# A convolution pipeline on one core: the pointwise product three steps behind the first convolution instead of two

## The chip, the cores and the metric

The kernel runs on one core of a Trainium2 chip. The time is that of the device for one launch, in microseconds (us). The kernel before took 2635.43 us, the median of 3 runs (2634.55 to 2638.87). The engines are PE (TensorE; its weight loads are PEld), DVE (VectorE), ACT (ScalarE), POOL (GpSimd) and SP (SyncE, which only issues DMAs here). ACT issues DMAs too. TensorE's clock has two levels, 1.2 and 2.4 GHz; the profile gives the granted clock as a share of the full one.

## The reference, cut to what matters

A small vision tower: a tokenizer of convolutions, one attention layer and one soft mixture of experts, each with a residual and a layer norm. Only the tokenizer is touched. On 64 images of 3 x 112 x 112:

```python
x = gelu(bn(conv(x, w0, 1, 1), s0, b0))            # 3 -> 12 channels, 3x3
# the 112x112 picture is cut in 7 x 7 regions of 16 x 16; each has depthwise and pointwise weights of its own
y = gelu(bn(conv(xr, wdw, 1, 1, groups=G * G * C), sdw, bdw))   # depthwise 3x3
y = bn(conv(y, wpw, 1, 0, groups=G * G), spw, bpw)              # pointwise 12 -> 12
x = gelu(y + xr)
x = gelu(bn(conv(x, w1, 4, 0), s1, b1))            # 4x4, stride 4
x = gelu(bn(conv(x, w2, 2, 0), s2, b2))            # 2x2, stride 2
x = bn(conv(x, w3, 2, 0), s3, b3)                  # 2x2, stride 2: 49 tokens of 192
```

All of it is in float32.

## The kernel before, in words

`conv_phase` works through the 49 regions r, in 7 grid rows gy of 7 columns g (r = 7 gy + g), all 64 images at once. A tile of a region is three planes t of 128 partitions x 512. The work is software-pipelined in steps; every engine runs the same loop over the steps in an order written out by hand, and engines meet only at semaphores.

In step s TensorE does, in this order: the first convolution of region s (`first_conv`, L633 and L635), at some steps the second and third convolution of a finished grid row (L714, L723), the depthwise product of region s-1 (`depthwise`, L655), the pointwise product of region s-2 (`pointwise`, L671), and at some steps a strided convolution (`strided_conv`, L695). `strided_at` says at which: columns 0 to 3 of row gy (group 0) at step 7 gy + 6, columns 4 to 6 (group 1) at step 7 gy + 9, the last at `LAST_STEP`.

Between these products the data goes so:

- VectorE casts and splits the image part of the region (`split`), builds the weights of depthwise and pointwise product (`depthwise_matrices`, `pointwise_matrices`), adds product, bias and residual (`add`, L568, counted by `pw_add`) and writes the tokens.
- ScalarE applies the gelus: `first_gelu` (L276) into G, which has two slots (r % 2); `depthwise_gelu` (L283) into D, two slots as well (the second lies in Y1, so the profile calls it Y); `last_gelu` (L294) within GQ; `strided_gelu` (L302); `second_gelu` (L307).
- The partitions must be reordered for the pointwise product, and DMAs do it: `move_residual` (L316, on ScalarE's queue, four DMAs of 192 KB) copies G to GQ; SyncE (L237, four DMAs of 192 KB) copies D to DQ, two slots, after `dw_act` says that the gelu of r is done and `pw_mm` that the product of r-2, which read the same slot, is done. Between these, SyncE issues the image loads of the next grid row (L208, L211, L214), three per step in six of seven steps.

What a step waits for: the pointwise product of r waits for the DMA into DQ of r (`dq`). `first_gelu` of r waits until the copy of region r-2 has left its slot of G (`gx`), `depthwise_gelu` of r until D of r-2 has been copied (`dq`), `add` of r until the residual of r is in GQ (`gx`). `move_residual` also waits until the strided convolution of the grid row above has read the part of GQ that it overwrites (`c1_mm`).

PSUM: first convolution, depthwise, pointwise and strided product take two sets of three banks in turn (`bank_sets`), so each job waits until the job two before it has been read: that is what the waits on `c0_act`, `dw_act`, `pw_add` and `c1_act` at the head of each job are.

After the last step come attention (from about 861 us) and the experts, which hold no changed line.

Of the kernel before, what the change touches and what calls it, by code (L numbers as in the profile page):

```python
# [22 lines left out]
GRID = 7  # L23
# [4 lines left out]
REGIONS = GRID * GRID  # L28
# [8 lines left out]
KS = KLO + KX  # L37
XW = SIDE + 2
GW = RS + 2
LAST_STEP = REGIONS + 1  # L40
NREG = HALF * RS
Q = RS // 4
SLOT = 64
# [4 lines left out]

def strided_at(step):

    found = [(gy, 0) for gy in range(GRID) if step == GRID * gy + 6]
    return found + [(gy, 1) for gy in range(GRID) if step == min(GRID * gy + 9, LAST_STEP)]


def bank_sets():

    order = []
    for step in range(LAST_STEP + 1):
        if step < REGIONS:
            order.append(("c0", step))  # L60
        if 1 <= step <= REGIONS:
            order.append(("dw", step - 1))
        if step >= 2:
            order.append(("pw", step - 2))
        order += [("c1", x) for x in strided_at(step)]
    return {job: 3 * (n % 2) for n, job in enumerate(order)}

# [5 lines left out]
def conv_phase(nc, a, XT, Y1, ident):  # L73

    x = a["x"]
    with ExitStack() as ctx:
# [167 lines left out]
        def _(act):  # L244
# [41 lines left out]
            def last_gelu(r):  # L286
                g = r % GRID
                for t in range(3):
                    act.wait_ge(pw_add, 3 * r + t + 1)
                    if g:  # L290
                        act.wait_ge(g3, 3 * r)
                    src = residual(g, t).rearrange("p b (x k) -> p k b x", k=4)
                    dst = GQ[:, g, NREG * t:NREG * t + NREG].rearrange("p (k b x) -> p k b x", k=4, b=HALF)
                    act.activation(dst, src, ACT.Gelu).then_inc(g3, 1)  # L294
# [23 lines left out]

            for step in range(LAST_STEP + 1):
                if step < REGIONS:  # L320
                    first_gelu(step)
                if step >= 10 and step % GRID == 3:
                    second_gelu(step // GRID - 1)
                if 1 <= step <= REGIONS:
                    depthwise_gelu(step - 1)
                if step < REGIONS:
                    move_residual(step)
                if step >= 2:
                    last_gelu(step - 2)
                for gy, k in strided_at(step):  # L330
                    strided_gelu(gy, k)
            second_gelu(GRID - 1)

        @block.gpsimd
# [58 lines left out]
        def _(dve):  # L393
# [178 lines left out]
            for step in range(LAST_STEP + 1):  # L572
                if step + 1 < REGIONS:
                    split(step + 1)
                if step < REGIONS:
                    depthwise_matrices(step)
                if 1 <= step <= REGIONS:
                    pointwise_matrices(step - 1)
                if step >= 2:
                    add(step - 2)  # L580
                if step >= 11 and step % GRID == 4:
                    tokens(step // GRID - 1)
            tokens(GRID - 1)

# [1 line left out]
        def _(pe):  # L586
# [34 lines left out]
            def first_conv(r):  # L621
                base = BANKS["c0", r]
                pe.wait_ge(x_split, r + 1)
                if r < 3:
                    wait(pe, c0_act, 3 * r)
                if strided_at(r - 1):
                    pe.wait_ge(pw_add, 3 * (r - 2))
                else:
                    wait(pe, dw_act, 3 * (r - 1))
                taps = [(pw, px, kx) for kx in range(3) for pw, px in ((0, 0), (0, 1), (1, 0))]  # L630
                for n, (pw, px, kx) in enumerate(taps):
                    for h, rows in enumerate(XR):
                        mm(ps[:, base + h, :], W0[rows, pw, kx, :], XS[rows, r % 2, px, :, kx:kx + RS], start=(n == 0), stop=(n == 8))  # L633
                for n, (pw, px, kx) in enumerate(taps):
                    ins = mm(ps[:, base + 2, :], W0B[:, pw, kx, :], XS[:, r % 2, px, :, kx:kx + RS], start=(n == 0), stop=(n == 8))  # L635
                ins.then_inc(c0_mm, 1)

            def depthwise(r):
                base = BANKS["dw", r]
                pe.wait_ge(wd_ok, r + 1)  # L640
                pe.wait_ge(c0_act, 3 * (r + 1))
                if r == 1:
                    pe.wait_ge(dw_act, 3)
                for gy, k in strided_at(r):
                    pe.wait_ge(c1_act, 8 * gy + 4 * (k + 1))
                wait(pe, pw_add, 3 * (r - 1) if r == REGIONS - 1 or not strided_at(r) else 0)
                for kx in (1, 0, 2):
                    lo, hi = max(0, 1 - kx), min(RS, RS + 1 - kx)
                    for q in range(4):
                        of = slice(32 * q, 32 * q + 32)  # L650
                        for t in range(3):
                            to = 32 * ((q + TURN[t]) % 4)
                            out = ps[to:to + 32, base + t, :].rearrange("p (b x) -> p b x", x=RS)[:, :, lo:hi]
                            v = G[of, r % 2, :, t, lo + kx - 1:hi + kx - 1]
                            ins = mm(out, WD[of, r % 2, t, kx, :], v, start=(kx == 1), stop=(kx == 2))  # L655
                ins.then_inc(dw_mm, 1)

            def pointwise(r):
                base = BANKS["pw", r]
                pe.wait_ge(wp_ok, r + 1)  # L660
                pe.wait_ge(c0_act, 3 * min(r + 3, REGIONS))
                if r == REGIONS - 2:
                    pe.wait_ge(c1_act, 8 * GRID - 4)
                if r == REGIONS - 1:
                    pe.wait_ge(dw_act, 3 * REGIONS)
                pe.wait_ge(dq[r % 2], 64 * (r // 2 + 1))

                def blocks(src, to, w, start, stop):
                    for q in range(4):
                        m, of = slice(32 * q, 32 * q + 32), 32 * ((q + to) % 4)  # L670
                        ins = mm(ps[of:of + 32, base + to, :], WP[m, r % 2, w, :], DQ[m, r % 2, NREG * src:NREG * src + NREG],  # L671
                                 start=start, stop=stop)
                    return ins

                blocks(2, 2, 6, True, False)
                blocks(0, 0, 0, True, False)
                blocks(1, 1, 1, True, False)
                blocks(0, 2, 4, False, False)
                blocks(2, 0, 2, False, True).then_inc(pw_mm, 1)
                blocks(2, 1, 3, False, True).then_inc(pw_mm, 1)  # L680
                blocks(1, 2, 5, False, True).then_inc(pw_mm, 1)

            def strided_conv(gy, k):
                lo, hi = GROUPS[k]
                wait(pe, c3_dve, 4 * gy)
                pe.wait_ge(dw_act, 3 * min(GRID * gy + (6, 9)[k], REGIONS))
                pe.wait_ge(g3, 3 * (gy * GRID + hi))

                def part(kx, rest, start, stop):
                    for q in range(4):  # L690
                        for h in range(2):
                            m = 32 * ((q + (2 if rest else h)) % 4)
                            at = NREG * (2 if rest else h) + P * kx
                            w = W1[m:m + 32, 1 + h if rest else 0, kx, :]
                            ins = mm(ps[64 * h:64 * h + 64, strided_banks(gy, k)[q], 0:P * (hi - lo)], w, GQ[m:m + 32, lo:hi, at:at + P],  # L695
                                     start=start, stop=stop)
                    return ins

                for kx in range(4):
                    ins = part(kx, 0, kx == 0, False)  # L700
                ins.then_inc(c1_half, 1)
                pe.wait_ge(c1_half, 2 * gy + k + 1)
                for kx in range(4):
                    ins = part(kx, 1, False, kx == 3)
                ins.then_inc(c1_mm, 1)
# [20 lines left out]

            for step in range(LAST_STEP + 1):
                if step < REGIONS:
                    first_conv(step)
                if step >= 10 and step % GRID == 3:  # L730
                    second_conv(step // GRID - 1)
                if step >= 11 and step % GRID == 4:
                    third_conv(step // GRID - 1)
                if 1 <= step <= REGIONS:
                    depthwise(step - 1)
                if step >= 2:
                    pointwise(step - 2)
                for gy, k in strided_at(step):
                    strided_conv(gy, k)
            second_conv(GRID - 1)  # L740
# [939 lines left out]
```

## Time and profile before

| | |
|---|---|
| the profiled execution's own time | 2636.61 us |
| its span, first to last instruction | 2634.9 us, mean granted clock 0.952 |
| median of the runs | 2635.43 us |
| convolution stage | 67 us (first convolution) to 860 us (end of the third) |
| busy over the whole span | PE 2355.2, DVE 1302.2, ACT 1151.7, POOL 138.2 us |
| DMA over the whole span | 99.85 MB, nearly all in the convolution stage |
| DMA sizes, per issue | G to GQ 192 KB, D to DQ 192 KB, images 224, 14 and 14 KB |

The profile's page cuts the span in 40 slices; in each line a digit is the busy share in tenths:

```
PE   2898999899997874189999999999999999999998
PEclk9899999999998885599999999999999999999999
DMA  5888889987874000400000000000000000000000
```

The first 13 slices of 66 us are the convolution stage. TensorE is busy nine tenths there, and the 16 DMA engines are busy eight to nine tenths, which they are nowhere else.

### The profile page before, as it was taken

The numbers are of one execution on the slowest core, as the hardware profiler recorded it, in microseconds if no ns is written. First come the engines' busy times: TensorE is split into PE (matmuls) and PEld (weight loads), VectorE is DVE, ScalarE is ACT, GpSimd is POOL, SyncE is SP. The second block draws the span as 40 slices with busy tenths as digits, with TensorE's granted clock in tenths as the row PEclk, the third lists the DMA queues.
The fourth block names the chain that finished last, engine by engine and source line by source line (L and its number), as shares of the span: only waits on it lengthen the run. The fifth ranks groups of instructions, "written<-read, shape, count | busy, mean of one in ns | idle before, by whom it ended". The sixth has DMA issues, their size and how long they took to land.

```text
span 2634.9 us, 54100 instructions
## 1 busy us (share of the span) xinstructions
PE 2355.2 (89%) x20387; PEld 1560.1 (59%) x20387; DVE 1302.2 (49%) x3188; ACT 1151.7 (44%) x1701; POOL 138.2 (5%) x241
## 2 busy tenths in 40 slices
PE   2898999898997874189999999999999999999998
PEld 1444444444553443167777777777777777777776
DVE  5343343333431235455555555555555555555554
ACT  0355454544543220244544545445454444544444
POOL 3000000000000000200000000000000000000000
PEclk9899999999998885599999999999999999999999
DMA  5888889987874000400000000000000000000000
GB/s 27 109 124 117 113 119 121 119 120 102 118 106 73 0 0 0 106 1 4 1 1 2 1 2 1 1 2 1 2 1 1 2 1 2 1 2 1 1 2 3
DMA packets 67605, 99.85 MB, mean 38 GB/s; under 512 B 45873, under 2 KB 53586, under 8 KB 67487
## 3 DMA queue, kind: packets, MB, share of 16 engines
q1 hardware_dynamic: 47256, 59.32, 16.4%
q10 hardware_dynamic: 20233, 38.86, 10.3%
q8 instruction: 88, 1.44, 0.3%
q14 instruction: 28, 0.23, 0.1%
HBM read 18.58 MB, written 2.41 MB: 8 GB/s over the span
## 4 chain that ended last, share of the span: by engine, by line
PE 48%; ACT 6%; issue 2%; DVE 1%; SPq 0%; DMA 0%; ACTq 0%; POOL 0%; POOLq 0%; DVEq 0%
PE psf L1429 12%; PE psf L1419 11%; PE psf L1462 9%; PE psf L1443 7%; PE psf L1454 3%; PE psf L1435 2%; ACT L1518 2%; ACT L1513 2%; ACT C L1510 1%; PE psf L1459 1%; PE psf L1468 1%; ACT HF L1518 1%; PE psf L1471 1%; DVE ZT L1614 1%; SPq L1329 0%
## 5 line engine op out<-in xcount | busy, mean ns | idle before, releaser
L1518 ACT ACTIVATE HF<-psf 128x768 f32<-128x768 f32 x512 | 387.1, 808 | 258.2 <-PE psf L1419 257.7
L1429 PE MATMUL psf<-HF,CT 128*64 128x384 f32 x2048 | 386.8, 499 | 0.6 <-DVE YT L1584 0.6
L1419 PE MATMUL psf<-R,FD 64*128 64x384 f32 x3072 | 339.1, 352 | 7.8 <-ACT HF L1518 7.8
L568 DVE SCALAR_TENSOR_TENSOR GQ<-ps,TQB,GQ 128x512 f32<-128x512 f32 x147 | 101.7, 746 | 468.4 <-PE ps L671 421.6
L1462 PE MATMUL psf<-FW,YT 128*128 128x384 f32 (+1 forms) x1280 | 291.8, 357 | 1.8 <-DVE LT L1600 1.8
L1443 PE MATMUL psf<-FW,ZT 128*128 128x192 f32 x1536 | 291.9, 325 | 0.7 <-DVE ZT L1614 0.7
L1462 PEld LDWEIGHTS psf<-FW,YT 128*128 128x128 f32 (+1 forms) x1280 | 211.1, 188 | 135.0 <-issue 133.0
L1419 PEld LDWEIGHTS psf<-R,FD 64*128 64x128 f32 x3072 | 256.7, 185 | 53.0 <-issue 37.1
L1443 PEld LDWEIGHTS psf<-FW,ZT 128*128 128x128 f32 x1536 | 259.0, 189 | 2.7 <-issue 1.8
L1611 DVE COPY ZS<-psf 128x384 f32<-128x384 f32 x256 | 142.7, 557 | 237.7 <-PE psf L1429 236.4
L1575 DVE TENSOR_TENSOR R<-psf,R 128x384 fp32r<-128x384 f32 x256 | 142.8, 558 | 235.8 <-ACT R L1504 235.8
L1504 ACT ACTIVATE R<-psf 128x384 fp32r<-128x384 f32 x256 | 125.8, 492 | 295.7 <-PE psf L1462 295.7
L671 PE MATMUL ps<-DQ,WP 32*32 32x512 f32 x2744 | 169.3, 691 | 72.5 <-DMA DQ<-Y 37.1
L294 ACT ACTIVATE GQ<-GQ 128x512 f32<-128x512 f32 x147 | 157.3, 1135 | 141.1 <-DVE GQ L568 141.1
L1429 PEld LDWEIGHTS psf<-HF,CT 128*64 128x64 f32 x2048 | 124.3, 136 | 156.5 <-issue 156.4
L1614 DVE COPY ZT<-psf 128x384 f32<-128x384 f32 x256 | 142.5, 557 | 56.3 <-PE psf L1435 37.7
L671 PEld LDWEIGHTS ps<-DQ,WP 32*32 32x32 f32 x2744 | 74.8, 112 | 147.9 <-issue 136.9
L655 PE MATMUL ps<-G,WD 32*32 32x480 f32 (+1 forms) x3528 | 153.6, 581 | 2.8 <-ACT Y L302 2.8
L276 ACT ACTIVATE G<-ps,b0v 128x512 f32<-128x512 f32 x147 | 90.4, 685 | 112.5 <-PE ps L635 112.5
L633 PE MATMUL ps<-XS,W 54*128 54x512 f32 x882 | 132.1, 443 | 7.8 <-ACT G L276 3.4
L633 PEld LDWEIGHTS ps<-XS,W 54*128 54x128 f32 x882 | 85.3, 197 | 75.0 <-issue 52.4
L635 PE MATMUL ps<-XS,W0B 118*128 118x512 f32 x441 | 128.5, 438 | 0.0
(251 smaller groups left out, 2648.8 us busy)
## 6 DMA issues: line engine op xcount, KB each, us to landing
GQ<-G ACTq DMA_DIRECT2D x196, 192.0 KB, 5.9
DQ<-D SPq DMA_DIRECT2D x100, 192.0 KB, 9.2
DQ<-Y SPq DMA_DIRECT2D x96, 192.0 KB, 9.3
X<-in_x SPq DMA_DIRECT2D x42, 224.0 KB
out_tokens<-fo SPq DMA_DIRECT2D x64, 36.8 KB
FW<-in_fw SPq DMA_DIRECT2D x1, 2304.0 KB, 15.2
X<-in_x SPq DMA_DIRECT2D x72, 14.0 KB
C<-in_fw SPq DMA_DIRECT2D x2, 384.0 KB
```

The costliest lines, as they stand in the source:

```text
L294: act.activation(dst, src, ACT.Gelu).then_inc(g3, 1)
L633: mm(ps[:, base + h, :], W0[rows, pw, kx, :], XS[rows, r % 2, px, :, kx:kx + RS], start=(n == 0), stop=(n == 8))
L655: ins = mm(out, WD[of, r % 2, t, kx, :], v, start=(kx == 1), stop=(kx == 2))
L671: ins = mm(ps[of:of + 32, base + to, :], WP[m, r % 2, w, :], DQ[m, r % 2, NREG * src:NREG * src + NREG], start=start, stop=stop)
L1419: ins = mm(ps[:, HB + 2 * c + img, 0:HH], D[IMG[img], e % 2, pd, P * c:P * c + P], R[IMG[img], e % 2, pr, cols], start=(n == 0), stop=(n = ...
L1429: ins = mm(ps[IMG[img], ZB, 0:HH], CT[:, i // 2 % 2, c, IMG[img]], HF[:, 2 * (i % 2) + c, img, :], start=(c == 0), stop=(c == 1))
L1443: ins = mm(ps[:, OB, 0:E], ZT[:, i % 2, x, :], W2[:, 3 * i + x, :], start=(i + x == 0), stop=(i == STAGES - 1 and x == 2))
L1462: ins = mm(b[:, 0:HH], YT[0:rows, s, py, :], W1[0:rows, pw, HH * i:HH * i + HH], start=(n == 0), stop=(n == 4))
L1518: act.activation(HF[:, 2 * (i % 2) + c, :, :], ps[:, HB + 2 * c:HB + 2 * c + 2, 0:HH], ACT.Gelu_apprx_tanh).then_inc(h_act, 1)
L1575: dve.tensor_tensor(R[:, e % 2, 1, cols], b[:, 0:HH], R[:, e % 2, 0, cols].bitcast(F32), ALU.subtract).then_inc(m_cp, 1)
L1611: dve.tensor_copy(ZS[:, i % 2, :], ps[:, ZB, 0:HH]).then_inc(z_cp, 1)
L1614: dve.tensor_copy(ZT[:, i % 2, :, :], b[:, 0:3 * P].rearrange("p (x n) -> p x n", n=P)).then_inc(m_cp, 1)
```

## The change

The pointwise product, the addition and the last gelu of a region come in step r+3 instead of r+2; the strided convolutions, the second and third convolution and the tokens come one step later; the loop has one step more (51 instead of 50 as its last). The waits on banks are rewritten for the new order of jobs. In steps from 7 on whose number leaves 0 or 3 when divided by 7, `move_residual` is issued after the strided gelu instead of before the last gelu. On SyncE nothing is changed in the code, but its wait on `pw_mm` of region r-2 is now for a product of the same step.

```diff
-LAST_STEP = REGIONS + 1
+LAST_STEP = REGIONS + 2
...
-    found = [(gy, 0) for gy in range(GRID) if step == GRID * gy + 6]
-    return found + [(gy, 1) for gy in range(GRID) if step == min(GRID * gy + 9, LAST_STEP)]
+    found = [(gy, 0) for gy in range(GRID) if step == GRID * gy + 7]
+    return found + [(gy, 1) for gy in range(GRID) if step == min(GRID * gy + 10, LAST_STEP)]
...
-        if step >= 2:
-            order.append(("pw", step - 2))
+        if step >= 3:
+            order.append(("pw", step - 3))
...
# ScalarE
-                if step >= 10 and step % GRID == 3:
+                if step >= 11 and step % GRID == 4:
                     second_gelu(step // GRID - 1)
                 if 1 <= step <= REGIONS:
                     depthwise_gelu(step - 1)
-                if step < REGIONS:
+                held = step >= GRID and step % GRID in (0, 3)
+                if step < REGIONS and not held:
                     move_residual(step)
-                if step >= 2:
-                    last_gelu(step - 2)
+                if step >= 3:
+                    last_gelu(step - 3)
                 for gy, k in strided_at(step):
                     strided_gelu(gy, k)
+                if step < REGIONS and held:
+                    move_residual(step)
...
# VectorE
-                if 1 <= step <= REGIONS:
-                    pointwise_matrices(step - 1)
-                if step >= 2:
-                    add(step - 2)
-                if step >= 11 and step % GRID == 4:
+                if 2 <= step <= REGIONS + 1:
+                    pointwise_matrices(step - 2)
+                if step >= 3:
+                    add(step - 3)
+                if step >= 12 and step % GRID == 5:
                     tokens(step // GRID - 1)
...
# TensorE, first_conv
-                if r < 3:
+                if r < 4:
                     wait(pe, c0_act, 3 * r)
-                if strided_at(r - 1):
-                    pe.wait_ge(pw_add, 3 * (r - 2))
+                elif strided_at(r - 1):
+                    pe.wait_ge(pw_add, 3 * (r - 3))
                 else:
-                    wait(pe, dw_act, 3 * (r - 1))
+                    pe.wait_ge(dw_act, 3 * (r - 1))
# depthwise
-                if r == 1:
-                    pe.wait_ge(dw_act, 3)
-                for gy, k in strided_at(r):
-                    pe.wait_ge(c1_act, 8 * gy + 4 * (k + 1))
-                wait(pe, pw_add, 3 * (r - 1) if r == REGIONS - 1 or not strided_at(r) else 0)
+                if r < 3 or r == REGIONS - 1:
+                    wait(pe, dw_act, 3 * r)
+                elif strided_at(r):
+                    for gy, k in strided_at(r):
+                        pe.wait_ge(c1_act, 8 * gy + 4 * (k + 1))
+                else:
+                    pe.wait_ge(pw_add, 3 * (r - 2))
# pointwise
-                pe.wait_ge(c0_act, 3 * min(r + 3, REGIONS))
-                if r == REGIONS - 2:
+                if r < REGIONS - 3:
+                    pe.wait_ge(c0_act, 3 * (r + 4))
+                elif r < REGIONS - 1:
+                    pe.wait_ge(pw_add, 3 * r)
+                else:
                     pe.wait_ge(c1_act, 8 * GRID - 4)
-                if r == REGIONS - 1:
-                    pe.wait_ge(dw_act, 3 * REGIONS)
# strided_conv
-                pe.wait_ge(dw_act, 3 * min(GRID * gy + (6, 9)[k], REGIONS))
+                pe.wait_ge(dw_act, 3 * min(GRID * gy + (7, 10)[k], REGIONS))
...
# TensorE's loop
-                if step >= 10 and step % GRID == 3:
+                if step >= 11 and step % GRID == 4:
                     second_conv(step // GRID - 1)
-                if step >= 11 and step % GRID == 4:
+                if step >= 12 and step % GRID == 5:
                     third_conv(step // GRID - 1)
                 if 1 <= step <= REGIONS:
                     depthwise(step - 1)
-                if step >= 2:
-                    pointwise(step - 2)
+                if step >= 3:
+                    pointwise(step - 3)
```

## Rows read from the trace of the kernel before

**Rows 1.** Busy time by stretches; the first of five grid rows, then their sum.

```profile
core 0: us, PE busy (x) PEld busy (x) DVE busy (x) ACT busy (x) POOL busy (x), PEclk, DMA share, GB/s
211.90:318.60 106.70, 97.13 (x1393) 50.98 (x1389) 41.16 (x137) 53.89 (x73) 0.00 (x0) 0.97 0.87 117
...
sum 542.80, PE 492.47 PEld 257.64 DVE 206.01 ACT 269.61 POOL 0.00; mean PE 98.49 PEld 51.53 DVE 41.20 ACT 53.92 POOL 0.00
```

**Rows 2.** TensorE's waits up to 801 us: us in total, times, longest.

```profile
PE ps L671 <- DMA DQ<-Y: 37.1, 16, 4.3
PE ps L671 <- DMA DQ<-D: 26.9, 13, 4.1
```

**Rows 3.** TensorE's timeline: start, duration, operation [idle before, releaser].

```profile
263.62 2.78 PE L671 MATMUL ps<-DQ,WP 32*32 32x512 f32 x56 [1.18 <-DMA DQ<-Y]
266.33 7.51 PE L695 MATMUL ps<-GQ,W 32*64 32x512 f32 x128
273.77 2.58 PE L633 MATMUL ps<-XS,W 54*128 54x512 f32 x18
...
278.80 2.93 PE L655 MATMUL ps<-G,WD 32*32 32x512 f32 x70
...
284.40 2.59 PE L633 MATMUL ps<-XS,W 54*128 54x512 f32 x18
...
296.46 5.18 PE L671 MATMUL ps<-DQ,WP 32*32 32x512 f32 x56 [3.93 <-DMA DQ<-Y]
...
312.91 5.80 PE L695 MATMUL ps<-GQ,W 32*64 32x384 f32 x128
```

**Rows 4.** Busy time by stretches, columns as in rows 1, around that wait.

```profile
292.80:302.00 9.20, 5.54 (x60) 1.83 (x62) 1.55 (x3) 2.39 (x4) 0.00 (x0) 0.63 1.10 128
```

**Rows 5.** SyncE's timeline in the step that starts at 284.40.

```profile
294.44 2.44 SPq L237 DMA_DIRECT2D DQ<-D  x4
```

**Rows 6.** Line L237, the copies D to DQ: time from issue to landing.

```profile
DMA to landing us min/median/max: 3.5/9.2/14.2
```

**Rows 7.** TensorE's timeline at the end of the convolution stage.

```profile
799.86 2.57 PE L633 MATMUL ps<-XS,W 54*128 54x512 f32 x18
...
820.76 4.38 PE L655 MATMUL ps<-G,WD 32*32 32x512 f32 x72 [2.78 <-ACT Y L302]
...
834.80 5.34 PE L671 MATMUL ps<-DQ,WP 32*32 32x512 f32 x56 [7.09 <-DMA DQ<-D]
842.87 7.30 PE L695 MATMUL ps<-GQ,W 32*64 32x384 f32 x128 [2.73 <-ACT GQ L294]
852.36 3.38 PE L714 MATMUL ps<-Y,W 64*64 64x448 f32 x32 [2.18 <-ACT Y L302]
857.02 3.41 PE L723 MATMUL ps<-Y,W 128*96 128x224 f32 x16 [1.28 <-ACT Y L307]
```

**Rows 8.** TensorE's timeline at the start of the convolution stage.

```profile
89.89 4.21 PE L633 MATMUL ps<-XS,W 54*128 54x512 f32 x18 [2.03 <-ACT D L283]
...
101.69 2.78 PE L671 MATMUL ps<-DQ,WP 32*32 32x512 f32 x56 [1.05 <-DMA DQ<-D]
104.40 2.58 PE L633 MATMUL ps<-XS,W 54*128 54x512 f32 x18
```

**Rows 9.** ScalarE's timeline, with the DMAs that it issues (ACTq).

```profile
289.55 1.85 ACT L276 ACTIVATE G<-ps,b0v 128x512 f32<-128x512 f32 x3 [1.77 <-PE ps L635]
...
292.64 1.12 ACTq L316 DMA_DIRECT2D GQ<-G  x2
```

**Rows 10.** Line L316, copies G to GQ: issue time (ns min/median/max) and landing.

```profile
L316 ACTq DMA_DIRECT2D GQ<-G x196: 474/617/2049, 77.6 to 810.5; - x196
...
DMA to landing us min/median/max: 3.4/5.9/13.5
```

**Rows 11.** DMA traffic of the same five grid rows, 211.9 to 754.7 us.

```profile
DMA packets 30252, 62.63 MB, mean 115 GB/s; under 512 B 21291, under 2 KB 21291, under 8 KB 30184
```

**Rows 12.** Busy time by stretches, columns as in rows 1, in the first row.

```profile
104.40:143.00 38.60, 31.48 (x413) 16.44 (x409) 16.56 (x57) 20.65 (x27) 0.00 (x0) 0.96 1.05 140
```

## The prediction

> **What bounds the kernel now.** I read first busy time by stretches, then TensorE's waits, then the timelines of TensorE, SyncE and ScalarE, and last the DMA rows. The change lies wholly in the convolution stage, from 67 us to 860 us of the span. One grid row of regions is 7 steps; five such rows, cut at the start of a first convolution, take 542.80 us, 108.56 us each, and TensorE is busy 98.49 us of each by the mean, no other engine over 54 [rows 1]. So TensorE bounds the stage, with gaps. Nearly all of the gaps are one wait: up to 801 us the pointwise product (L671) waits 37.1 us in 16 places and 26.9 us in 13 for the DMAs that fill DQ [rows 2]. The TensorE timeline shows what such a wait does [rows 3]: the step at 273.77 has none and ends at 284.40, 10.63 us; the next has one of 3.93 us, and its pointwise product then takes 5.18 us where the one at 263.62 took 2.78. The granted clock of that stretch is 0.63, a mean of time at 2.4 GHz and at 1.2 GHz [rows 4]. Each wait is paid twice.
>
> Why it waits: SyncE issues DQ of region s-1 at 294.44, 10.04 us into the step [rows 5]. The product that reads it comes in the next step, 7.92 us after that step's start (10.63 less one pointwise product of 266.33 - 263.62 = 2.71, rows 3), so 8.5 us after the issue. One DQ transfer lands 9.2 us after its issue by the median and 14.2 at worst [rows 6], and the last of the four is issued some 1.8 us after the first.
>
> A rule of the Trainium skill bears on the second payment ("TensorE: Matmul & The Clock Gate", section on HAM oscillation): products that wait on DMA again and again restart at the low clock each time. The row at 0.63 agrees; without the rule only the waits would count, which is the rival "half" below.
>
> **The change part by part.**
>
> 1. The pointwise product comes one step later. From DQ's issue to its use there are now 18.55 us (one step of 10.63 and 7.92), if the issue is at the end of the step. It is that late because SyncE waits for `pw_mm` of region r-2 as well (DQ has two slots), and that product now ends the same step; before, it ended the step ahead and cost nothing. Some 0.6 us later than now, and behind it on SyncE stand only the X loads of the next step, not needed for a step or more. Worst landing 14.2 + 1.8 = 16.0 < 18.55. All waits on DQ between steps go, and the low clock with them.
>
>    The sum goes by what is left at full clock. Step: 10.63. Strided convolution of group 0: 273.77 - 266.33 = 7.44; of group 1: 5.80 less the 0.07 by which one job's record overlaps the next, 5.73 [rows 3]. Second and third convolution: 3.38 and 3.41 less 0.07 each, 6.65 together (their durations at the end of the stage [rows 7]). A row: 7 x 10.63 + 7.44 + 5.73 + 6.65 = 94.2 us, against 108.56.
>
>    From the first convolution at 104.40 [rows 8] to that at 799.86 [rows 7] lie 695.5 us: 45 steps, 6 strided convolutions of each group, 6 second and third. At full clock: 478.4 + 79.0 + 39.9 = 597.3. **Gain 98.2 us.**
>
> 2. Filling. The first convolution at 89.89 waits 2.03 us for the depthwise gelu; with the new waits (`c0_act` alone while r < 4) it waits for a gelu that ends beside the depthwise product. The pointwise product at 101.69 leaves the head, its wait of 1.05 and its own 2.71 [rows 8]. Gain 5.8; the 2.71 comes back at the end.
>
> 3. Draining. Now from 799.86 to 857.02 + 3.41 = 860.43: 60.6 us. It holds a wait of 2.78 before the last depthwise product (nothing covers the strided gelu), 7.09 before the last pointwise one, and low clock in both (4.38 and 5.34) [rows 7]. After: step 10.63; depthwise and pointwise 5.60 (284.40 - 278.80); strided 7.44, which covers the last DQ transfer; two pointwise products 5.4; then as now the wait of 2.73, 7.30, 2.18 + 3.38, 1.28 + 3.41. Sum 49.4. **Gain 11.2.** The extra step holds no new work.
>
> 4. The other moved instructions. Additions and last gelus keep their distance to the pointwise product, strided convolutions theirs to the last gelu; the bank waits keep the distance of two jobs. Their cost I take as nothing: it lies under TensorE's 10.63 us a step, where ScalarE still idles 1.77 us before the first gelu [rows 9]. The range of this cost is 0 to 1 us a step; I take 0, the nearest row.
>
> 5. The held moves. In 13 steps (numbers from 7 on with remainder 0 or 3) ScalarE issues the copy G to GQ after the strided gelu instead of after the depthwise gelu. Its G slot is needed by the first gelu two steps on. The strided gelus take 2.8 us (the wait for them [rows 7]), then the issues start; the need comes 10.63 + 5.03 (a first convolution, 278.80 - 273.77) after the end of the strided product: 12.9 us remain. GQ transfers land in 5.9 us by the median, 13.5 at worst [rows 10], 15.3 with the issues before them. Cost between 0 and 2.4 each, 0 to 31 in all; the median row is far inside, so I take 0.
>
> 6. DMA backlog. The engines now hold no pause between waits. The five rows moved 62.63 MB [rows 11], 12.5 MB each. In the first stretch, where no strided product gives a pause, they moved 140 GB/s at a busy share of 1.05 [rows 12]: they were full. A row needs 12.5 / 0.140 = 89.5 us, or by share 0.87 x 106.70 = 92.8 us [rows 1], under 94.2. But a plain step with image loads carries 1.83 MB (8 copies of 192 KB and loads of 224, 14 and 14 KB, by the page's sizes), 13.1 us against 10.63, so 2.5 us of backlog a step until a strided product gives it back. A landing of 16.0 becomes 18.5 in the second plain step, right at the limit of 18.55, and grows further in the first row, which has six plain steps. Cost between 0 (no landing passes the limit) and 5.6 us a row (the rival "DMA takes over", below); I take 1.5, nearer to the landing rows, which reach the limit but hardly pass it: 7 x 1.5 = 10 us.
>
> Page against row here: "DMA: Bandwidth & Descriptors" of the Trainium skill, section "Where 436 GB/s comes from", gives 435 GB/s for copies within SBUF. By it, called an estimate, a row needs 29 us and term 6 is zero, total 2521. The row of 140 GB/s at a full share decides for me.
>
> Sum: 98.2 + 5.8 + 11.2 - 10 = 105 us. The profiled execution took 2636.6 us (span 2634.9), 1.2 over the median of 2635.4; I take it from the own time: 2636.6 - 105 = **2531 us**. The 1774 us behind the stage hold no changed line and only start sooner.
>
> **The rivals.**
>
> - *DMA takes over.* For it: full shares in plain steps. Against: 92.8 < 94.2. It needs the pauses of the engines to survive: they idle 0.13 x 106.70 = 13.9 us a row, while TensorE does strided work, and DQ and D have only two slots. If half survives, a row takes 92.8 + 7 = 99.8, 5.6 over 94.2; on 6.9 rows 39 us: 2636.6 - 115.2 + 39 = 2560. Range 2548 to 2580.
> - *Half.* The waits go (64.0 and the 7.09), the clock doesn't come back: 2636.6 - 71 - 2 = 2563. Against: the step at 273.77 runs at full clock as soon as nothing waits.
> - *Nothing.* The wait moves on to the slots (D, DQ, G) with the same step time: 2636. Against: worst landings are below 18.55.
> - *Slower.* [...] An issue on ScalarE takes 0.62 us by the median and 2.05 at most [rows 10]. If backlog made all four take 2.05, the group would take 8.2 instead of 2.4 (from 292.64 on [rows 9]), and the last and the next first gelu would be 5.8 late; 1.77 is slack, and 0.9 more lies between that gelu's end (7.0 into the step) and the pointwise product that waits for it (7.92): 3.1 us a step, 49 steps, 152 us: 2636.6 - 115 + 152 = 2673. It decides from 115 / 49 = 2.3 us lost a step, issues of 1.9 us each. Few issues are near that now.
>
> **How the numbers follow.** Forecast 0.72 (own range 2519 to 2548); DMA takes over 0.14; half 0.05; nothing 0.04; slower 0.05. This kernel can tell 0.2%, 5 us, from no change. Faster 0.91, same 0.04, slower 0.05. The lower end is the sum without term 6 and 2 us below it, 2519; the upper reaches over half, and most of the DMA case: 2570. Left out are the tail of that case, nothing and slower.
>
> **What would show it.** Right: no wait of TensorE for DQ from the third row on over 1 us; pointwise products at 2.8 us; rows of 94 to 97 us; the stage's end near 755; last gelus untouched. DMA case: waits of L671 on DQ or of the first gelu on GQ remain in every row, shares near 1.0 in all windows. Slower: issues on ScalarE of 1.5 us and more, and TensorE waiting on ScalarE's first gelu. Wrong, whichever: a row above 100 us.

## The result

The changed kernel takes 2574.86 us (median of 4 runs, 2572.41 to 2577.15) against 2634.99 us for the kernel before, timed beside it: ratio 0.9773, 95% interval 0.9753 to 0.9794. That is 60 us faster, where 105 were forecast: 2575 lies above the range of 2519 to 2570. The wait that I meant to remove is gone, and half of what its removal should have gained went into another wait.

The profiled execution took 2577.15 us, its span is 2575.4. TensorE's waits from 70 to 801 us of the kernel after (us in total, times, longest), the answer to [rows 2]:

```profile
PE ps L677 <- issue: 12.3, 8, 5.3
PE ps L701 <- issue: 10.2, 4, 6.1
PE ps L636 <- issue: 6.7, 4, 3.4
PE ps L701 <- ACT GQ L294: 3.9, 1, 3.9
...
PE ps L660 <- issue: 2.1, 1, 2.1
PE ps L677 <- DMA DQ<-Y: 1.5, 1, 1.5
...
PE ps L638 <- issue: 0.4, 1, 0.4
PE ps L677 <- DMA DQ<-D: 0.2, 1, 0.2
```

(L677 is the pointwise product, L701 the strided one, L636 and L638 the first convolution, L660 the depthwise product.) The waits for DQ fell from 71 to 1.7 us. In their place stand 31.7 us of "issue" in 18 places: TensorE idles, and no semaphore, no other engine and no data transfer released it. Before, there were 3.1 us of that.

Five grid rows after, cut like those of [rows 1] (TensorE, its loads, DVE, ACT, POOL, granted clock, DMA share, GB/s):

```profile
206.60:305.80 99.20, 96.25 (x1395) 55.80 (x1389) 41.13 (x137) 53.88 (x73) 0.00 (x0) 0.98 0.96 129
305.80:409.30 103.50, 98.70 (x1392) 55.63 (x1389) 41.24 (x137) 53.98 (x73) 0.00 (x0) 0.97 0.90 124
409.30:514.40 105.10, 97.97 (x1399) 54.78 (x1391) 41.23 (x137) 53.98 (x73) 0.00 (x0) 0.97 0.89 122
514.40:621.50 107.10, 97.41 (x1399) 55.28 (x1392) 41.24 (x137) 55.72 (x77) 0.00 (x0) 0.97 0.93 122
621.50:718.70 97.20, 96.57 (x1391) 56.38 (x1390) 41.24 (x137) 52.07 (x70) 0.00 (x0) 0.98 0.76 116
```

102.4 us a row by the mean, where 94.2 plus 1.5 were forecast and 108.6 stood before. The stretch with the lowest DMA share, the last, in which hardly any images are left to load, is the shortest. The share alone does not set the time, though: the first stretch has the highest, 0.96, and is the second shortest. It depends on whether the data stands in the way at the moment at which TensorE needs something, as the next rows show.

One such stall, in TensorE's timeline after (start, duration, operation [idle before, releaser]):

```profile
494.34 2.93 PE L660 MATMUL ps<-G,WD 32*32 32x512 f32 x70
496.83 0.60 PE L677 MATMUL ps<-DQ,WP 32*32 32x512 f32 x2
496.86 0.58 PE L660 MATMUL ps<-G,WD 32*32 32x480 f32 x2
497.02 2.55 PE L677 MATMUL ps<-DQ,WP 32*32 32x512 f32 x48
504.89 1.93 PE L677 MATMUL ps<-DQ,WP 32*32 32x512 f32 x6 [5.31 <-issue]
506.75 1.58 PE L701 MATMUL ps<-GQ,W 32*64 32x384 f32 x16
```

It falls into the middle of a pointwise product, 50 of its 56 records done. All its semaphores had been met before the first. What came late can be seen in the DMA queues (q1 is SyncE's, q10 ScalarE's). First the queues from 489.6 to 501.5 us (packets, MB, share of 16 engines), then from 501.5 to 506:

```profile
q1 hardware_dynamic: 402, 0.87, 54.5%
q10 hardware_dynamic: 179, 0.71, 44.6%
```

```profile
q1 hardware_dynamic: 423, 0.17, 46.5%
q8 instruction: 1, 0.02, 2.6%
```

For twelve microseconds the 16 engines are full with data (54.5 + 44.6%) and not one packet of queue q8 starts; the last had started at 489.49. Then one comes, 16 KB of kind "instruction", from 501.55 to 503.46 us, and 1.4 us after its end TensorE goes on. Before the ends of 17 of the 18 stalls a q8 packet started 2.8 to 3.8 us earlier; before the last one's, 4.3 us. The five rows above hold 55 of these packets and 13,927 TensorE records, 253 to a packet: q8 is TensorE's own code, one block for some 250 instructions. A grid row takes 11 blocks.

The places of the stalls settle it. If one counts all of TensorE's rows in the trace up to a stall (products, weight loads, and the semaphore and register rows, which the figures above leave out), the first three stalls come after 961, 1217 and 1473 rows, the one shown above after 11,714. All 18 lie at 1217 plus a multiple of 256, within two rows: TensorE stops at the ends of its blocks and nowhere else. The 14 traces behind this document together have 167 stalls in the stage put down to issue, and 165 lie at such a place (the other two, of 0.7 us each, are in `a_late`, below). The one after 11,714 rows comes back in every variant of the changed kernel except `a_half`.

The stall shown can be added up. TensorE passed the end of the block before at 492.87 us and ran out at 499.58 (504.89 - 5.31), 6.7 us later. The packet with the next block started 8.7 us after 492.87, and TensorE went on 3.3 us after that start: 8.7 + 3.3 - 6.7 = 5.3 us.

The Trainium skill ("Runtime: NRT & Kernel Launch", section "Instruction fetch mechanics") says that an engine fetches its instructions by DMA in blocks of 16 KiB, 256 instructions, ahead of use, and calls the cost "mostly hidden". The trace agrees with the size of the block (16 KB a packet, stalls 256 rows apart). Hidden is the fetch here only while the DMA engines have room: in the five rows, at a DMA share of 0.89 by the mean, TensorE lost 23.2 us to it, in the same rows of `a_half`, at 0.27, nothing.

### The profile page after: what moved, and what is told of

It is laid out like the page before. It is cut to its first block, busy times and chain, and to the rows that moved or that the text cites. A ratio compares the mean times of both kernels' runs of the same rounds, so it can differ in the third digit from the quotient of the medians.

```text
span 2575.4 us, 54097 instructions
## 1 busy us (share of the span) xinstructions
PE 2340.9 (91%) x20387; PEld 1583.7 (61%) x20387; DVE 1302.4 (51%) x3188; ACT 1151.3 (45%) x1701; POOL 137.8 (5%) x241
## 4 chain that ended last, share of the span: by engine, by line
PE 49%; ACT 7%; issue 2%; DVE 1%; SPq 0%; DMA 0%; ACTq 0%; POOL 0%; POOLq 0%; DVEq 0%
PE psf L1435 13%; PE psf L1425 11%; PE psf L1468 9%; PE psf L1449 7%; PE psf L1460 3%; PE psf L1441 2%; ACT L1524 2%; ACT L1519 2%; ACT C L1516 1%; PE psf L1465 1%; PE psf L1474 1%; ACT HF L1524 1%; PE psf L1477 1%; DVE ZT L1620 1%; SPq L1335 0%
## 5 line engine op out<-in xcount | busy, mean ns | idle before, releaser
L1468 PEld LDWEIGHTS psf<-FW,YT 128*128 128x128 f32 (+1 forms) x1280 | 211.9, 189 | 135.0 <-issue 133.0
L677 PE MATMUL ps<-DQ,WP 32*32 32x512 f32 x2744 | 160.6, 594 | 14.0 <-issue 12.3
L660 PE MATMUL ps<-G,WD 32*32 32x480 f32 (+1 forms) x3528 | 153.2, 578 | 2.1 <-issue 2.1
L636 PE MATMUL ps<-XS,W 54*128 54x512 f32 x882 | 134.2, 446 | 12.4 <-issue 6.7
L636 PEld LDWEIGHTS ps<-XS,W 54*128 54x128 f32 x882 | 87.5, 198 | 73.6 <-issue 51.8
L638 PE MATMUL ps<-XS,W0B 118*128 118x512 f32 x441 | 129.2, 439 | 0.4 <-issue 0.4
L1441 PE MATMUL psf<-ident,ZS 128*128 128x128 f32 x768 | 125.7, 273 | 0.0
## 6 DMA issues: line engine op xcount, KB each, us to landing
X<-in_x SPq DMA_DIRECT2D x42, 224.0 KB, 10.6
X<-in_x SPq DMA_DIRECT2D x72, 14.0 KB, 10.2
```

What stands on the lines that cost most here:

```text
L1441: ins = nc.tensor.transpose(b[:, P * x:P * x + P], ZS[:, i % 2, P * x:P * x + P], ident[:, :])
L1468: ins = mm(b[:, 0:HH], YT[0:rows, s, py, :], W1[0:rows, pw, HH * i:HH * i + HH], start=(n == 0), stop=(n == 4))
```

## The experiments

Each was timed against the kernel before. "Issue time" is TensorE's idle time put down to issue in the convolution stage of the profiled execution.

**Less data, and the loads in other places.** `a_noimg` and `b_noimg` are the changed kernel and the kernel before without the image loads of grid rows 2 to 6; those rows work on old images:

```diff
-                    if gy < GRID - 1 and g < 6:
+                    if gy < 1 and g < 6:
...
-                    dve.wait_ge(x_loaded, 16 * (18 * gy + 12))
+                    dve.wait_ge(x_loaded, 16 * (18 * min(gy, 1) + 12))
```

> The changed kernel, but SyncE loads the images of the first two grid rows only and the later rows reuse them (the output is then not the reference's); 12% fewer bytes in the stage, and the 448-byte packets are gone. Theory CODE (TensorE's own instructions come by DMA in blocks of 16 KB, and a block has to wait behind the data that is already queued on the DMA engines; when it is late TensorE runs dry, which the trace calls 'issue'): the backlog goes, so TensorE's idle time put down to issue falls from 31.7 us to under 6, the stage ends by 765 us instead of 800, total 2530 to 2545. Theory DENSE (TensorE's stream of small products is simply faster than any code fetch, whatever else the DMA engines do): issue time stays at 25 to 35 us, total 2565 to 2575. Theory SLOTS (my rival of the prediction, waits for DQ and GQ): the waits on DQ are 1.7 us already, so nothing to win by them, 2573.

Measured: 2541.27 us, ratio 0.9650 (0.9632 to 0.9669), issue time 12.8 us, the stage ends at 764.7. The total is in the range of CODE, the issue time is twice what I gave it; 7.3 us of it are three stalls in the first grid row, whose loads this kernel still makes. DENSE and SLOTS are out.

> The same omission (images of the first two grid rows only) in the kernel before. All theories: the transfers of a step last 10.5 instead of 13 us, DQ lands up to 2.7 us earlier and the waits of L671 fall from 71 us to 15 to 35; with the low clock behind them 2560 to 2600. CODE adds: with a_noimg it gives what the change is worth when the DMA engines have room, which is what is left of the DQ waits, 30 to 60 us.

Measured: 2622.18 us, 0.9962 (0.9948 to 0.9976). A miss: I expected at least 32 us and got 10. The waits for DQ still are 63.0 us, in 16 places instead of 30. The loads stand behind DQ on SyncE's queue, so most of DQ's lateness is likely to come from the two groups of copies and not from the images. So the change is worth 81 us (2622 to 2541) when no images are loaded, and 60 when they are.

`a_imgmove`, same bytes:

```diff
+LOADS = {0: (0, 1), 1: (2,), 4: (3, 4), 5: (5,)}
...
-                    if gy < GRID - 1 and g < 6:
-                        if g == 0:
-                            sp.wait_ge(x_split, GRID * gy + 1)
-                            sp.wait_ge(x_cleared, 2)
-                        image_rows(gy + 1, g // CIN, g % CIN)
+                    if gy < GRID - 1 and g == 0:
+                        sp.wait_ge(x_split, GRID * gy + 1)
+                        sp.wait_ge(x_cleared, 2)
+                    for n in LOADS.get(g, ()) if gy < GRID - 1 else ():
+                        image_rows(gy + 1, n // CIN, n % CIN)
```

> The changed kernel with the six image loads of a grid row issued by SyncE in steps with remainder 0 (two), 1 (one), 4 (two), 5 (one) instead of one in each of the remainders 0 to 5, so that none is added to the backlog of the plain steps ahead of the second strided convolution. Same bytes. CODE: the block that is needed in that step (remainder 3) is no longer behind 13 us of data; issue time falls from 31.7 to 8 to 18 us, total 2545 to 2562. DENSE and any theory of bytes alone: 2575, no change.

Measured: 2553.14 us, 0.9694 (0.9671 to 0.9717), issue time 21.1 us. The total is as CODE expected, the issue time 3 us above its range; the stalls ahead of the second strided convolution shrank, but two of 2.0 and 3.2 us came up in the first one, which now had two loads ahead of it.

**More code?** `a_nops`: `pe.nop()` twice behind each product of the first loop of `first_conv`.

> The changed kernel with two empty instructions on TensorE's queue behind each of the 18 products of the first part of a first convolution: 36 more instructions a step on some 310, the same products, the same DMAs. CODE: 12% more code blocks, each with the same wait behind data, so issue time rises from 31.7 to 42 to 60 us and the total to 2585 to 2610. DENSE: it rises also, by the share of the code, to some 36 us. A theory by which the stalls are not about instructions (the data transfers disturb TensorE's reads or its weights): no change beyond the empty instructions' own time, at most 0.2 us a step.

Measured: 2575.87 us, 0.9791 (0.9774 to 0.9809), issue time 34.2 us. Inconclusive: the page of this run counts 88 code packets of q8 and 54,097 instructions, as without the empty instructions, so no code was added and the kernel was the same one again. It shows at least how far the issue time of one kernel differs between two executions, here by 2.5 us.

**Half the bytes.** `a_half` leaves out the second half of each copy from region 7 on; the copy to GQ, the one to DQ likewise:

```diff
+                    n = 3 * NREG // (1 if r < GRID else 2)
-                    act.dma_start(GQ[32 * q:32 * q + 32, g + 1, :],
-                                  G[q:P:4, r % 2, :, :, :].rearrange("p b t x -> p (b t x)")).then_inc(gx[r % 2], 16)
+                    act.dma_start(GQ[32 * q:32 * q + 32, g + 1, 0:n],
+                                  G[q:P:4, r % 2, :, :, :].rearrange("p b t x -> p (b t x)")[:, 0:n]).then_inc(gx[r % 2], 16)
```

> The changed kernel, but from region 7 on each copy G to GQ and D to DQ moves only the first half of each partition's bytes (3072 instead of 6144; the rest keeps old data, so the output is not the reference's). Same number of DMAs, same TensorE instructions. CODE: the data ahead of a code block is halved, so after the first grid row TensorE's idle time put down to issue falls from some 22 us to under 2, and with the low clock behind it the total to 2530 to 2542; the first row keeps its 9 us. DENSE: issue time unchanged, 2575. If the wider delay were in reading the slots (number of DMAs and not bytes), also 2575.

Measured: 2533.51 us, 0.9626 (0.9605 to 0.9648). TensorE's waits in its stage that are of issue or DQ, and its five grid rows (columns as above):

```profile
PE ps L638 <- issue: 3.4, 1, 3.4
PE ps L662 <- issue: 2.2, 1, 2.2
PE ps L679 <- issue: 1.9, 1, 1.9
PE ps L679 <- DMA DQ<-Y: 1.6, 1, 1.6
```

```profile
205.20:675.50 470.30, 469.01 (x6954) 272.76 (x6947) 205.68 (x685) 269.52 (x365) 0.00 (x0) 1.00 0.27 74
```

All four waits lie before 138 us, in the first grid row, which still copies all bytes. After that there is none. A row takes 470.30 / 5 = 94.06 us; the prediction had 94.2. The stage ends at 756.3 us, where the prediction named 755. TensorE runs through the same 55 blocks of code denser than in any other kernel here and at full clock. So the code can be fetched fast enough, and it is the data ahead of it that makes it late: CODE, not DENSE.

**The first grid row.** `a_pre`: all loads of grid row 1 ahead of the steps (with a semaphore of their own for grid row 0); `a_preA`: the same and the plan of `a_imgmove`; `b_preA`: both in the kernel before.

```diff
+            sp.wait_ge(x_cleared, 2)
+            for h in range(2):
+                for c in range(CIN):
+                    image_rows(1, h, c)
```

> The changed kernel with all image loads of grid row 1 issued before the steps, while the weights are prepared and the DMA engines have room, instead of in steps 0 to 5; later rows as in the changed kernel. CODE: of the three stalls between 110 and 137 us (2.1 + 3.4 + 0.4 us and one DQ wait of 1.5, some 12 us lost with the low clock) most goes: 7 to 12 us less, 2563 to 2568. DENSE: no change, 2575.

> Both: grid row 1 loaded ahead and the loads of the later rows in steps with remainder 0 (two), 1, 4 (two), 5. CODE: the two gains add, 22 + 9 = 31 us less than the changed kernel: 2540 to 2550. If they overlap: 2553.

> The same two edits of the image loads in the kernel before the change. There the DMA waits are each of one step's own transfers (DQ is needed 8.5 us after its issue), and the loads stand behind DQ on SyncE's queue; so the edits win little: 2620 to 2632. A theory by which the order of image loads is worth its gain by itself, whatever the distance of the pointwise product: 2600.

Measured: 2579.65 us, 0.9795 (0.9772 to 0.9817); 2555.54, 0.9705 (0.9683 to 0.9728); 2646.14, 1.0047 (1.0030 to 1.0063). All three miss. In the first two the preload stands in the way of what the start needs: the first convolution begins at 73.19 instead of 66.9 us, which eats the few microseconds won in the first row (issue time there 5.0 us, before 5.9, and no wait for DQ). The third is 14 us above its range: the waits for DQ rose from 71 to 76 us. It does say that this plan of the loads is worth nothing, or less, without the later pointwise product.

**The same bytes, bunched.** `a_late`: `held = True`; `a_lateA`: that and the plan of `a_imgmove`.

> The changed kernel with the copy G to GQ issued after the last gelu and the strided gelu in every step, not in 13 of them: the same bytes, but the two groups of four copies no longer start within 3 us of each other, so less is queued at any moment. CODE: the longest delay of a code block falls from 13 to about 9 us in plain steps, issue time from 31.7 to 10 to 20 us, total 2548 to 2562, less what a later first gelu costs (its slot is released later; up to 0.5 us a step would eat all of it). DENSE or a theory of bytes alone: 2575 or slower. SLOTS: GQ lands after its first gelu is due (11.8 us from issue to need, four copies take 8 to 12): TensorE waits on ScalarE, 2580 to 2620.

> That and the image loads in steps with remainder 0 (two), 1, 4 (two), 5. CODE: issue time 5 to 12 us, total 2538 to 2552. SLOTS as above: slower than the 2553 of the image edit alone.

Measured: 2640.99 us, 1.0019 (1.0003 to 1.0034), and 2618.20, 0.9951 (0.9936 to 0.9965). Both are wrong, `a_late` by some 80 us and `a_lateA` by 66 (57.9 us of issue time in 21 places), and for a reason that the timelines show. SyncE's and then ScalarE's in `a_late`:

```profile
404.07 2.44 SPq L237 DMA_DIRECT2D DQ<-Y  x4
406.56 0.59 SPq L208 DMA_DIRECT2D X<-in_x  x1
```

```profile
405.47 1.31 ACTq L316 DMA_DIRECT2D GQ<-G  x2
```

The last gelu, too, waits for the end of the pointwise product. So GQ now starts 1.4 us behind DQ, and the images come among its issues: all eleven issues of the step lie between 404.07 and 408.59 us. I had bunched what I meant to spread. In the changed kernel GQ starts some 2.5 us before DQ (385.40 and 387.95 us in one plain step), and the same issues take 7.2 us, until 392.61. TensorE's waits in `a_late`, 70 to 870 us:

```profile
PE ps L701 <- issue: 31.3, 11, 5.1
PE ps L677 <- issue: 14.8, 8, 4.4
PE ps L636 <- issue: 14.2, 5, 4.4
PE ps L701 <- ACT GQ L294: 4.1, 1, 4.1
PE ps L638 <- issue: 4.0, 2, 3.7
PE ps L660 <- issue: 3.9, 2, 2.3
```

68.2 us of issue time, more than twice the changed kernel's, with the same bytes, the same DMAs and the same code. ScalarE's first gelu did wait for its slot of G, 16.6 us in 5 places, but TensorE never waited for that gelu or for DQ in the steps, so SLOTS is wrong as well. So the total is no confirmed forecast of CODE, which expected the opposite sign; it is a strong run for CODE all the same, read afterwards. Only when the data is queued has changed, 26 of the 28 stalls lie at the ends of code blocks, and the whole gain of the change is gone.

**A better plan.** `a_imgC`: `LOADS = {0: (0,), 1: (1,), 3: (2,), 4: (3, 4), 5: (5,)}`, in the changed kernel; `b_imgC` in the kernel before.

> The changed kernel with image loads in steps with remainder 0, 1, 3 (one each), 4 (two), 5 (one). Against the plan 0 (two), 1, 4 (two), 5 it takes one load from ahead of the strided convolution of group 0 and puts one ahead of that of group 1. CODE: stalls of 2 to 3 us in the strided convolution of group 0 go down, one of about that size comes back in group 1: 2548 to 2562, issue time 15 to 25 us. Bytes alone: 2553, the same.

> The kernel before the change with the image loads in steps with remainder 0, 1, 3 (one each), 4 (two), 5 (one). TensorE waits for DQ of the step before, which stands behind two groups of copies whatever the image loads do: CODE expects 2618 to 2640, issue time below 5 us. If the image plan were worth its 32 us by itself: 2600.

Measured: 2542.80 us, 0.9660 (0.9642 to 0.9678), and 2641.00, 1.0027 (1.0013 to 1.0041). TensorE's issue time in `a_imgC`:

```profile
PE ps L637 <- issue: 5.2, 4, 2.9
...
PE ps L702 <- issue: 1.9, 3, 0.9
PE ps L661 <- issue: 1.8, 1, 1.8
PE ps L678 <- issue: 1.7, 3, 0.8
```

10.6 us, less than I gave it, and 4.7 of that in the first grid row. The total, too, lies 5 us below the range; why this plan beats that of `a_imgmove` by 10 us was not foreseen, but the stalls of 2.0 and 3.2 us are gone. It is the fastest kernel here that computes everything: some 90 us under the kernel before, 32 under the changed one, from one table of six numbers. In the kernel before the same table costs 7 us, and ends 1 us above what was expected; the waits for DQ are 74.7 us there, the issue time 5.2.

## Why the prediction was wrong

- **Term 1, the steps between 104.40 and 799.86.** The removal was right: 64 us of DQ waits in 29 places became 1.5 in one. The sum was wrong. The first convolution of region 3 starts at 94.22 us, that of region 48 at 746.40, as these rows of the timeline after show:

```profile
94.22 2.57 PE L636 MATMUL ps<-XS,W 54*128 54x512 f32 x18
...
746.40 2.59 PE L636 MATMUL ps<-XS,W 54*128 54x512 f32 x18
```

  652.2 us, where full clock gives 597.3: 54.9 are lost, and term 6 allowed 10. Of these 31.0 are issue time (31.7 less 0.7 at the drain) and 1.5 the one wait for DQ. Some 15 of the remaining 22 are an estimate for the low clock: the granted clock was at its lower level, 1.2 GHz, for 34.1 us of this stretch, 3.3 of them idle, and the rest ran at half speed (in `a_half` the clock was 1.00). The last 7 no row places. What the clock did behind the stall of 5.31 us (columns as above):

```profile
504.89:508.50 3.61, 3.61 (x30) 1.06 (x38) 1.59 (x3) 0.84 (x1) 0.00 (x0) 0.50 0.18 59
```

  The prediction's "each wait is paid twice" says too much, for waits and for stalls. In [rows 3] the product behind the wait of 1.18 us took 2.78 us, as without one; only that behind the wait of 3.93 took 5.18. And the clock fell behind seven of the 18 stalls.
- **Term 6 is the step that failed.** I had the backlog right: DMA at full share, 13.1 us of transfers in steps of 10.63. I asked of it only whether DQ and GQ come in time. They nearly always do: TensorE waited for DQ once in the steps, 1.5 us, and not at all in `a_late`. The worst landing of DQ was 21.8 us, beyond the limit of 18.55 as the term feared, but the median fell from 9.2 to 7.9 [rows 6]:

```profile
DMA to landing us min/median/max: 3.5/7.9/21.8
```

  I did not ask what else goes through the same engines. TensorE's code does, and it has no slot and no line in the program; the term gave 10 us and the stretch lost 54.9. The page had a line for it (q8, "instruction", 88 packets), and the kernel before already showed two stalls put down to issue.
- **The rival "DMA takes over"** gave 2560 (2548 to 2580), and the time fell there. Its place is right, its mechanism isn't: it expected waits of L671 on DQ or of a gelu on GQ in every row. There are two on DQ in all, and two of a gelu on a copy, 4.5 and 2.6 us. The other three rivals are refuted: the clock comes back, the time falls, and ScalarE's issues stayed at 0.62 us by the median.
- **Terms 2 and 3.** Filling: region 3 starts 10.2 us earlier, where 5.8 were forecast; the products of regions 0 to 2 also ran at the higher clock (region 2's took 7.7 us and now 5.0). Draining: 53.5 us instead of 49.4. The strided product came with a stall of 0.72 us, the last pointwise one with a wait of 0.22, the wait for the last gelu was 3.94 instead of 2.73, and the second convolution ran at the low clock, 4.99 instead of 3.38:

```profile
763.11 7.74 PE L701 MATMUL ps<-GQ,W 32*64 32x512 f32 x128 [0.72 <-issue]
...
774.25 2.78 PE L677 MATMUL ps<-DQ,WP 32*32 32x512 f32 x56 [0.22 <-DMA DQ<-D]
780.96 7.12 PE L701 MATMUL ps<-GQ,W 32*64 32x384 f32 x128 [3.94 <-ACT GQ L294]
790.24 4.99 PE L720 MATMUL ps<-Y,W 64*64 64x448 f32 x32 [2.15 <-ACT Y L302]
```

  The wait for the last DQ went from 7.09 to 0.22, as forecast.
- **The terms add up.** Forecast without term 6: the stage ends at 860.4 - 115.2 = 745.2. Measured: 796.50 + 3.41 = 799.9. Difference 54.7 = 54.9 - 4.4 (filling) + 4.1 (draining), within rounding.
- **Terms 4 and 5** cost nothing that a trace shows: no wait of TensorE for an addition or a slot between the start and the drain. (The held moves are 12, not 13, as the region number has to be below 49; at the same 2.4 us each the upper bound is 29 and not 31.)

What stays open: why a block waits as long as it does. No run here isolates the order in which a DMA engine takes its queues, so what sets the length of a single delay is not shown. The direct test, more code with the same data, is missing, as `a_nops` added none. The first grid row keeps 5 to 9 us of stalls in every version of the changed kernel.

## What to carry to other kernels

Where the DMA engines are near full, as here at a share of 0.9, an unrolled stream of small products needs them as well, for its own code. Read the profile's "instruction" queue and the idle time put down to "issue" before counting a removed wait as gained, and look at how much data is queued at one moment, not only at the bytes of a row. Spreading the loads over the steps with slack can then be worth as much as a change of the pipeline (here 32 us beside 60), and only after that change.

## What the runs showed of the hardware

- TensorE's code comes in packets of 16 KB, one for 256 of its rows in the trace (253 without the semaphore and register rows). It uses 11 in 94 us when nothing delays it (`a_half`).
- How far ahead a block is fetched: in `a_half`, whose DMA engines have room, a packet starts 0.4 us by the median after TensorE has passed the end of a block, and it is needed at the end of the next, 256 rows on. That left 5.3 to 11.8 us, 8.8 by the median. In the changed kernel it starts 2.5 us after the end of a block by the median and 8.8 at most; where it came too late TensorE ran dry at the same count each time.
- A code packet takes 0.95 us by the median behind the convolution stage, where the engines are nearly idle, and 1.7 in the stage, 2.2 at most. TensorE resumes 1.4 to 1.8 us after its end in 17 of the 18 stalls.
